# Routing weights of two feed-forward chunks spread by transfers instead of a product

### What does this kernel compute?

```python
def ffn(x):                                          # x: tokens x 128
    gates = softmax(x @ Wg.T); scores, inds = top_k(gates, 2)
    scores = scores / sum(scores)
    h = silu(x @ We_gate) * (x @ We_up)              # every expert
    y = sum over the two experts of scores * (h @ We_down)
    shared = silu(x @ Ws_gate.T) * (x @ Ws_up.T) @ Ws_down.T
    return y + sigmoid(x @ Wsg.T) * shared
x = x + 0.5 * ffn(layernorm(x))
x = x + attention(layernorm(x))
x = x + 0.5 * ffn(layernorm(x))
```

### What does the change do?

In chunks 2 and 3 of both stages the product with `sel` is left out. The weights, turned as float32, are stored to device memory (`cd`) and loaded back in broadcast form, each row to 64 partitions (or to 128 for the shared expert), in five pieces per chunk, by the queue of SyncE. `times_u` writes its result in place in PSUM, and `times_c` multiplies it by the loaded tile. The up product takes one of three banks, and in part of these blocks the gate product alternates between two. The routing of these chunks is placed some blocks earlier in the chunk before, and the out-projections of chunks 2 and 3 in the second stage are placed in other blocks. The two experts of a block are now `f` and `f + 8` instead of `2f` and `2f + 1`; the host orders the weights to match.

```diff
+SPREAD = (2, 3)
+SPREAD_USES = (0, 1)
+PIECES = ((0, 1), (1, 2), (2, 4), (4, 8))
+def u_bank(use, g):
+    if spread(use, g // NF):
+        return SPREAD_BANKS[(g - SPREAD[0] * NF) % len(SPREAD_BANKS)]
+    return U_BANKS[g % NF % 2]
+def g_bank(use, g):
+    first = SPREAD[0] * NF + (4 if use == 0 else 0)
+    extra_free = use in SPREAD_USES and g >= first and (use == 1 or g // NF == SPREAD[0])
+    return EXTRA_BANK if extra_free and g % 2 == 0 else G_BANK
+STATS_AT = ({2: 5, 3: 1}, {2: 7, 3: 7})
+SHIFT_AT = ({2: 6, 3: 2}, {2: 8, 3: 8})
+NORM_AT = (8, 9)
+COPY_X, LOW_X, LOGITS, COPY_LOGITS, TURN_LOGITS = (0, 1), (0, 1), (1, 2), (2, 3), (2, 3)
+ROUTE, EXPERTS, TANH, WEIGH, TURN_C = (3, 4), (3, 5), (4, 5), (5, 6), (7, 8)
...
+            def spread_weights(use, c):
+                sp.wait_ge(ffn_sems[use]["cT_ready"], c + 1)
+                sp.dma_start(cd[use, c, :, :], lgT[:]).then_inc(c_stored[use], 16)
+                sp.wait_ge(c_stored[use], (c - SPREAD[0] + 1) * 16)
+                for i, (lo, hi) in enumerate(PIECES):
+                    for half in range(2):
+                        sp.dma_start(c_tiles(use, c, lo, hi)[half * MH:(half + 1) * MH, :, :].rearrange("p f t -> p (f t)"),
+                                     cd[use, c, half * (NF - 2) + lo:half * (NF - 2) + hi, :].rearrange("f t -> (f t)")
+                                     .unsqueeze(0).broadcast_to([MH, (hi - lo) * CH])).then_inc(c_spread[use][c - SPREAD[0]][i], 16)
+                sp.wait_ge(ffn_sems[use]["h_ready"], SPREAD[0] * NF)
+                sp.dma_start(c_tiles(use, c, NF - 2, NF - 1).rearrange("p f t -> p (f t)"),
+                             cd[use, c, E:E + 1, :].broadcast_to([P, CH])).then_inc(c_spread[use][c - SPREAD[0]][len(PIECES)], 16)
+            spread_weights(0, 2)
             store_parts(0)
             sp.wait_ge(pads_loaded, 2 * 16)
             sp.wait_ge(parts_stored[0], STORES * 16)
             load_stack(0, 0, (0,))
+            spread_weights(0, 3)
             store_parts(1)
...
+            spread_weights(1, 2)
             for c in range(NCH - 1):
+                if c == NCH - 2:
+                    spread_weights(1, 3)
...
+                def evac_c(self, c):                      # ScalarE
+                    act.wait_ge(self.s["cT_psum"], c + 1)
+                    act.activation(lgT[:], ps[0:NR, FRONT_BANK, :], ACT.Copy).then_inc(self.s["cT_ready"], 1)
...
+                def turn_c(self, c):                      # TensorE
+                    pe.wait_ge(self.s["cp_ready"], c + 1)
+                    for t in range(TC):
+                        ins = pe.transpose(ps[0:NR, FRONT_BANK, t * P:(t + 1) * P], cf[:, t, :], ident[:])
+                    ins.then_inc(self.s["cT_psum"], 1)
                 def up(self, c, f, between=lambda: None):
                     s, g = self.s, c * NF + f
-                    ge(pe, s["sg_ready"], g)
-                    self.product(ps[:, G_BANK, :], wgh[:, f, :], wgl[:, f, :], c).then_inc(s["g_psum"], 1)
+                    ge(pe, s["sg_ready"], g if g_bank(self.use, g) == g_bank(self.use, g - 1) else g - 1)
+                    self.product(ps[:, g_bank(self.use, g), :], wgh[:, f, :], wgl[:, f, :], c).then_inc(s["g_psum"], 1)
                     between()
-                    ge(pe, s["su_done"], g - 1)
-                    self.product(ps[:, U_BANKS[f % 2], :], wuh[:, f, :], wul[:, f, :], c).then_inc(s["u_psum"], 1)
+                    if spread(self.use, c) and g - SPREAD[0] * NF >= len(U_BANKS):
+                        pe.wait_ge(s["h_ready"], g - 2)
+                    else:
+                        ge(pe, s["su_done"], g - 1)
+                    self.product(ps[:, u_bank(self.use, g), :], wuh[:, f, :], wul[:, f, :], c).then_inc(s["u_psum"], 1)
                 def weights(self, g):
-                    if g < 0:
+                    if g < 0 or spread(self.use, g // NF):
                         return
...
+                    if spread(self.use, g // NF):         # VectorE, times_u
+                        u = ps[:, u_bank(self.use, g), :]
+                        dve.tensor_tensor(u, u, sg[:, f % 2, :], ALU.mult).then_inc(s["su_done"], 1)
+                        return
...
+                    if spread(self.use, g // NF):         # VectorE, times_c
+                        c = g // NF
+                        lo = min(f, NF - 2)
+                        if f < NF - 2:
+                            dve.wait_ge(c_spread[self.use][c - SPREAD[0]][piece_of(f)], 2 * 16)
+                        else:
+                            dve.wait_ge(c_spread[self.use][c - SPREAD[0]][len(PIECES)], 16)
+                        dve.tensor_tensor(hidden(self.use, g), ps[:, u_bank(self.use, g), :], c_tiles(self.use, c, lo, lo + 1)[:, 0, :],
+                                          ALU.mult).then_inc(s["h_ready"], 1)
+                        return
```

More of the change, by code:

```diff
@@ L102 @@
 LAST_EXTRA_BANK = 4
+SPREAD_BANKS = (1, 2, 3)
 PROJ_BANKS = (1, 2, 3)
@@ L136 @@
 EARLY_AT = early_at()
+OUT_TURNS = {(0, 0): (2, 0, 2), (0, 2): (2, 2, 2), (0, 8): (3, 0, 2), (1, 0): (3, 2, 1), (1, 2): (3, 3, 1)}
+OUT_NORMS = {(0, 1): (2, 0, 2), (0, 3): (2, 2, 2), (0, 9): (3, 0, 2), (1, 1): (3, 2, 1), (1, 3): (3, 3, 1)}
+OUT_BACK = {(0, 4): 2, (1, 4): 3}
+OUT_COPY = {(0, 5): 2, (1, 5): 3}
+OUT_PROJECT = {(0, 6): 2, (1, 6): 3}
+OUT_ADD = {(0, 7): 2, (1, 7): 3}
 SECOND_Y = {(CB, 0): 0, (CB, 4): 1, (NCH - 1, 4): 2}
@@ L143, in first_lag, with spread, piece_of, turned_bank @@
     return 1 if use == 0 and c == 0 else 0
+SPREAD = (2, 3)
+SPREAD_USES = (0, 1)
+PIECES = ((0, 1), (1, 2), (2, 4), (4, 8))
+def spread(use, c):
+    return use in SPREAD_USES and c in SPREAD
+def piece_of(f):
+    return next(i for i, (lo, hi) in enumerate(PIECES) if lo <= f < hi)
+def turned_bank(use, c):
+    return (SIDE_BANK, EXTRA_BANK)[use] if spread(use, c + 1) and not spread(use, c) else FRONT_BANK
+def u_bank(use, g):
[11 more added lines that the diff above has]
+ROUTE, EXPERTS, TANH, WEIGH, TURN_C = (3, 4), (3, 5), (4, 5), (5, 6), (7, 8)
+def stats_at(use, c):
+    return STATS_AT[use][c + 2] if spread(use, c + 2) else 9
+def shift_at(use, c):
+    return SHIFT_AT[use][c + 2] if spread(use, c + 2) else -1
 def c_bank(use, g):
@@ L255, in macaron, with c_tiles @@
         TAIL = NCH * NF - 2
+        stacks4 = [v[:, 0:4].rearrange("p s c h t -> p (s c h t)").bitcast(F32).rearrange("p (f t) -> p f t", t=CH) for v in (Qs, Ks)]
+        stacks2 = [v[:, 4:6].rearrange("p s c h t -> p (s c h t)").bitcast(F32).rearrange("p (f t) -> p f t", t=CH) for v in (Qs, Ks)]
+        def c_tiles(use, c, lo, hi):
+            if lo == NF - 2:
+                return hid[:, 2 + c - SPREAD[0], :].unsqueeze(1)
+            if use == 1:
+                return stacks4[c - SPREAD[0]][:, lo:hi, :]
+            if c == SPREAD[0]:
+                return hid[:, 8 + lo:8 + hi, :]
+            return stacks2[lo // 4][:, lo % 4:(hi - 1) % 4 + 1, :]
         def hidden(use, g):
@@ L274, in macaron @@
         rows = nc.dram_tensor("rows", [2, B, CB, NQ, 2, GROUP, PAIRS, CH], BF16, kind="Internal").ap()
+        cd = nc.dram_tensor("cd", [2, NCH, NR, CH], F32, kind="Internal").ap()
         out_v = out.rearrange("(n p) d -> p n d", p=P)
@@ L306, in macaron @@
         ffn_sems = [{n: sem(f"{n}{k}") for n in FFN_SEMS} for k in range(2)]
+        c_stored = [sem(f"c_stored{k}") for k in range(2)]
+        c_spread = [[[sem(f"c_spread{k}{c}{i}") for i in range(len(PIECES) + 1)] for c in SPREAD] for k in range(2)]
         bqs_ready = sem("bqs_ready")
@@ L457, in _ @@
                                compare_op=ALU.not_equal, fill=1.0, base=0,
-                               pattern=[[-P // MH, E * MH // P], [-1, P // MH], [0, MH]], channel_multiplier=1)
+                               pattern=[[-1, E * MH // P], [-E * MH // P, P // MH], [0, MH]], channel_multiplier=1)
             step(pool.affine_select(out=sel[0:NR, E * MH // P:NF, :], in_=sel[0:NR, E * MH // P:NF, :],
@@ L492, in _ @@
                     low_h(s, c * NF + f - 2)
-                    if f == 0 and c + 1 < NCH:
+                    if f == 0 and c + 1 < NCH and not spread(0, c + 1):
                         front(s, c + 1)
+                    if f == shift_at(0, c):
+                        front(s, c + 2)
                     if c == 0 and f == 3:
@@ L521, in _ @@
                 for f in range(NF):
-                    if f == 0 and c + 1 < NCH:
+                    if f == 0 and c + 1 < NCH and not spread(1, c + 1):
                         front(s, c + 1)
+                    if f == shift_at(1, c):
+                        front(s, c + 2)
                     low_h(s, c * NF + f - 2)
@@ L545, in silu @@
                     ge(act, s["su_done"], g - 1)
-                    act.activation(sg[:, f % 2, :], ps[:, G_BANK, :], ACT.Silu).then_inc(s["sg_ready"], 1)
+                    act.activation(sg[:, f % 2, :], ps[:, g_bank(self.use, g), :], ACT.Silu).then_inc(s["sg_ready"], 1)
```

(96 more changed lines are left out.)

### What did one profiled run look like?

The page is one execution under the profiler, slowest core; times in us unless marked ns, Lnnn a source line. Parts: engine busy times, 40 slices in busy tenths (PEclk is TensorE's granted clock), DMA queues, the critical chain, the costliest instruction groups (busy, mean ns, idle before and its releaser), DMA issues.

```text
span 467.0 us, 8510 instructions
## 1 busy us (share of the span) xinstructions
PE 434.7 (93%) x3064; PEld 235.6 (50%) x3064; DVE 367.0 (79%) x770; ACT 314.9 (67%) x628; POOL 175.1 (37%) x189
## 2 busy tenths in 40 slices
PE   1989999999995899999999999999898999999996
PEld 0656666676562423232323232333436777767673
DVE  2958777778869899999999999998537686877753
ACT  5364667675553788888888888888796555464543
POOL 5165555544562503030303131313213454454553
PEclk9999999999996899999999999999999999999999
DMA  8730000321562140302020200000000000000000
GB/s 250 155 72 12 0 3 0 109 72 38 182 232 89 51 134 3 93 2 92 2 93 2 92 2 3 3 2 2 0 2 0 2 0 1 1 25 22 1 22 23
DMA packets 21598, 22.07 MB, mean 47 GB/s; under 512 B 2962, under 2 KB 17170, under 8 KB 21556
## 3 DMA queue, kind: packets, MB, share of 16 engines
q1 hardware_dynamic: 21556, 21.53, 15.4%
HBM read 11.74 MB, written 9.44 MB: 45 GB/s over the span
## 4 chain that ended last, share of the span: by engine, by line
PE 73%; DVE 11%; ACT 6%; issue 4%; POOL 3%; DMA 1%; POOLq 0%; DVEq 0%; ACTq 0%
PE ps L1002 15%; PE ps L988 11%; PE ps L775 7%; PE ps L955 7%; PE ps L777 6%; PE ps L776 6%; PE ps L842 3%; ACT pr L751 3%; PE ps L823 3%; PE ps L836 3%; PE ps L837 3%; PE ps L965 2%; POOL hl L476 2%; PE ps L894 2%; DVE pr L1211 1%
## 5 line engine op out<-in xcount | busy, mean ns | idle before, releaser
L751 ACT ACTIVATE pr<-ps 128x512 f32<-128x512 f32 (+2 forms) x320 | 154.1, 570 | 28.0 <-PE ps L988 26.5
L476 POOL TENSOR_TENSOR hl<-pr,hh 128x512 fp32r<-128x512 f32 x79 | 102.1, 1294 | 95.1 <-ACT hh L576 95.0
L1298 DVE TENSOR_REDUCE m<-ps 128x2 f32<-128x1024 f32 (+1 forms) x96 | 108.2, 1172 | 2.6 <-PE ps L965 0.9
L1201 DVE TENSOR_TENSOR pr<-ps,pr 128x512 f32<-128x512 f32 x80 | 55.1, 689 | 54.2 <-ACT pr L546 43.6
L515 POOL TENSOR_SCALAR_AFFINE_SELECT pr<-pr 128x512 f32<-128x512 f32 x64 | 41.5, 661 | 141.7 <-ACT pr L751 141.7
L546 ACT ACTIVATE pr<-ps 128x512 f32<-128x512 f32 x80 | 47.7, 597 | 66.0 <-PE ps L777 65.3
L988 PE MATMUL ps<-Qs,Ks 50*128 50x512 bf16 (+3 forms) x384 | 83.7, 331 | 2.8 <-ACT pr L751 2.2
L1002 PE MATMUL ps<-pr,Vs 128*9 128x512 f32 (+3 forms) x768 | 80.0, 489 | 0.9 <-POOL pr L515 0.9
L955 PE MATMUL ps<-Ks,Qs 48*128 48x512 bf16 (+3 forms) x384 | 73.5, 339 | 6.5 <-DVE m L1298 4.6
L988 PEld LDWEIGHTS ps<-Qs,Ks 50*128 50x128 bf16 x384 | 25.4, 94 | 77.9 <-ACT pr L751 69.0
L1211 DVE TENSOR_TENSOR pr<-ps,pr 128x512 f32<-128x512 f32 x80 | 54.3, 681 | 1.5 <-PE ps L823 0.7
(11 more groups left out here) (134 smaller groups left out, 632.0 us busy)
## 6 DMA issues: line engine op xcount, KB each, us to landing
rows<-oT SPq DMA_DIRECT2D x48, 128.0 KB
Qs<-rows SPq DMA_DIRECT2D x16, 256.0 KB, 3.6
Ks<-rows SPq DMA_DIRECT2D x16, 256.0 KB, 4.2
rows<-pads SPq DMA_DIRECT2D x2, 1024.0 KB, 11.2
x<-in_x SPq DMA_DIRECT2D x1, 768.0 KB, 10.4
out_dram<-x SPq DMA_DIRECT2D x3, 256.0 KB, 2.3
oT<-in_w_gate SPq DMA_DIRECT2D x1, 640.0 KB, 5.3
oT<-in_w_up SPq DMA_DIRECT2D x1, 640.0 KB, 6.6
```

Source lines behind the costliest of these rows:

```text
L476: pool.tensor_tensor(hl[:, g % 2, :], hidden(ffn_sems.index(s), g), hh[:, g % 2, :].bitcast(F32), ALU.subtract)\
L751: act.activation(pr[:, U % NPB, h:h + n, 0:w], ps[:, st_bank(i), 0:n * w].rearrange("k (h q) -> k h q", h=n), ACT.Exp)\
L1201: dve.tensor_tensor(su[:, g % 3, :], ps[:, U_BANKS[f % 2], :], sg[:, f % 2, :], ALU.mult).then_inc(s["su_done"], 1)
L1298: dve.reduce_max(old[:, pair:HQ:PAIRS], ps[:, banks[0]:banks[1] + 1, 0:w], AX.X).then_inc(a_done, 1)
```

### How long did it take before?

| | before |
|---|---|
| median of three runs | 469.38 us |
| profiled execution, its own time | 468.74 us |
| its span in the profile | 467.0 us |
| mean granted TensorE clock | 0.985 |
| TensorE busy | 434.7 us (93%) |
| VectorE busy | 367.0 us (79%) |
| ScalarE busy | 314.9 us (67%) |
| GpSimd busy | 175.1 us (37%) |
| moved by DMA | 22.07 MB |

### What was expected?

TensorE was taken to bound both feed-forward stages; 469.4 us less 9.2 for the dropped products and 0.3 more gave about 459.9 us, range 455.5 to 465.5, with attention untouched.

### What happened to the run time?

Change in run time: +0.76%.

| | before | after |
|---|---|---|
| median (17 runs each) | 469.87 us | 473.61 us |
| lowest and highest | 469.17, 472.11 us | 471.88, 475.52 us |
| ratio after to before | | 1.0076 (95% interval 1.0061 to 1.009) |
| profiled execution, its own time | 468.74 us | 475.52 us |
| its span | 467.0 us | 473.7 us |

A forecast was written before the change was run, and what follows sets the result against it.

The forecast's parts named there:

- The product's price: Feed-forward chunks 2 and 3, both stages: dropping the weight-spreading product saves TensorE 0.23 us per block, 40 slots, 9.2 us.
- at about 20 us it still fits a chunk shortened by 2.3 us: Feed-forward chunks: VectorE, keeping two multiplications per block, at about 20 us still fits a chunk 2.3 us shorter.
- up to 1 us more per stage: Border into the last chunk: with routing drawn forward, up to 1 us more gain per stage, partly eaten by bank waits.
- The named rival: Broadcast pieces land late, VectorE then TensorE wait; 4 us lost in each of four chunks, about 476 us; slower-by-over-1% chance 0.07.
- The estimate of 4 to 6 us for a store and the first piece: Added DMA in the feed-forward stages: storing the turned weights and loading the first broadcast piece takes 4 to 6 us.
- The room: Between turned weights and their first use: three blocks or more, about 7 us; transfers fit, narrowly in the second stage.

### Why was the prediction wrong?

The prediction was 459.9 us, 455.5 to 465.5; measured were 473.61 us, 0.76% above the kernel before, where 2% below was forecast.

**The product's price was nearly right.** It was put at 0.23 us for each of 40 blocks, 9.2 us. In the last chunk a block went from 2.31 to 2.10 us; at 0.21 us the gain over 40 blocks is an estimated 8.4 us, and it was spent elsewhere.

**The step that failed: "at about 20 us it still fits a chunk shortened by 2.3 us".** VectorE's load was judged by its sum over a chunk. The new schedule puts the routing of the next chunk at block 3, directly ahead of the sum of y and the statistics for attention at block 4, and from 78 to 96 us of the profile VectorE is busy 16.8 of 18 us, where it was busy 12.7 before. TensorE works only a few blocks behind it, so it ran dry: it waited 4.9 us in chunks 1 and 2 of the first stage, before 1.0 us. This crowding is the main cause of the measured outcome. With the sum and the statistics made for one tile of four, which cuts VectorE's work at block 4 by 1.18 us in each of two chunks, and nothing else changed, TensorE's waits fell by 2.4 us and the kernel took 470.11 us, ratio 1.0000 (0.9978 to 1.0023). That took away a part of the burst; a kernel without the burst was not run.

**The second failed step: routing drawn forward would bring "up to 1 us more per stage".** The sum had 0.3 us of gain for it. It cost. It is the price of the transfers: the weights have to be turned at block 7 or 8 so that a store and loads fit in, where the product took them in the next chunk. In the first stage the turn, the statistics that TensorE awaits at block 6 and the queue of SyncE left it little room in the placements tried. With the routing put behind the statistics, TensorE's wait for GpSimd's low part of the hidden rows, which had been the 4.9 us, fell to 2.5 us, but TensorE stood 3.7 us at the turn, and the time stayed at 473.85 us. With GpSimd's low part put ahead of the inverse root in its order it stood 5.1 us, mostly at the next thing that hangs on the same statistics (472.96 us). With the turn at block 9 the first stage's chunks 1 and 2 were back at the time of before, and TensorE waited 2.7 us for a stack whose transfers had been pushed back in the queue (472.96 us).

**The second stage loses too.** With the change in it alone, the kernel took 471.88 us, ratio 1.0042. TensorE waits 3.3 us in its chunks 0 and 1, where before it waited for nothing: the sum of the out-projection and the statistics of chunk 2 now stand ahead of the weights of chunk 1 on VectorE. The statistics taken one block later cut those waits to 2.2 us; that the rest has the same cause is argued from the trace and was not tried alone. Before the last chunk TensorE waits 1.1 us more for the weights.

**A part of VectorE's burst is small instructions that were held.** Beside GpSimd's subtraction, instructions that usually take 0.16 to 0.23 us took 1.2 to 1.3. On the way to TensorE's waits they make 1.0 us in chunk 2 of the first stage, 2.1 us in chunk 0 of the second and 1.1 us before the last chunk, an estimated 4.2 us of the 9.3 us waited in these places. They are part of what the prediction's sum over a chunk left out. With the statistics of the second stage one block later two of them took their usual 0.16 and 0.23 us, and the waits there fell by 1.1 us. How much they cost by themselves was not tried.

**The clock added to it.** In the profiled execution TensorE was busy 2.87 of 6 us from 90 to 96 us, and in the next 6.5 us the granted clock was 0.52, half of full speed (1.2 for 2.4 GHz): an estimated 3.1 us lost (6.5 x 0.48), and some 1.7 us more in chunk 1 (28 us at 0.94). The kernel before had 1.00 in both stages. The Trainium skill says in "TensorE: Matmul & The Clock Gate" (Part 1: The HAM clock gate) that an idle array falls to half rate and that this gate has just two levels; the stretch agrees, 0.52 after the 6 us in which TensorE was busy 2.87. The fall does not follow every stall. With a sixteenth of the bytes in the transfers the same 4.9 us of waits came with 1.00 in chunk 1 and 0.94 in chunk 2, and the two chunks took 64.7 us where they took 67.3; with GpSimd's order exchanged 5.1 us of waits came with 1.00 throughout. The changed kernel's runs spread from 471.88 to 475.52 us.

**The account of the profiled execution.** It is 6.7 us longer from the first chunk to the last block. Against an estimated 8.4 us saved stand 3.9 us more waiting in the first stage, 3.3 and 1.1 us in the second, an estimated 4.8 us of clock and 0.95 us between the stages, 14.05 us; some 1.0 us of moved work and small gaps are not attributed.

**The named rival was not it.** The prediction feared that pieces would land late. Loads of 128 KB took 3.1 us and loads of 256 KB 4.3 to 6.8 us, more than the transfers they were judged by (1.9 and 3.6 us). The estimate of 4 to 6 us for a store and the first piece held: SyncE waited up to 2.6 us for the store, and the piece took 3.1. The room was a little larger than written, as three blocks of a 26 us window over ten are 7.8 us and not 7. VectorE waited for no load, and with a sixteenth of the bytes the kernel took 474.11 us with the same 4.9 us of waits. The Trainium skill says in "SBUF — State Buffer" (SBUF: two separate sides) that engines and DMA reach this memory by separate ports and do not slow each other; the multiplication by the loaded tile agrees, 681 ns with all bytes and with a sixteenth.

### What carries over to other kernels?

Before moving a chain of small instructions forward, lay it beside what already stands in those blocks on the same engine, and count the engine's work block by block against the lead that its consumer has; a chunk's average hides a burst. Replacing a cheap operation by a transfer moves a deadline forward, and the price is paid where that earlier deadline meets others: TensorE's order, GpSimd's order, a DMA queue. If moving one wait lets the next take its place, look for the work that they share, and shrink it in a test: time given back one for one shows that the work was in the way.

### What was not expected of the hardware?

Instructions of VectorE on 4 to 68 columns, usually 0.16 to 0.23 us, took 1.2 to 1.3 us where GpSimd's subtraction ran beside them: the comparison at 88.72 us took 1.20 us next to one that began at 88.52 us, and the addition at 438.24 us 1.31 us next to one from 438.20 us. In the feed-forward stages the kernel before had two such instructions, of 1.20 and 1.21 us, and the changed kernel has seven. The instruction that halves the weights (128 x 4) never took over 0.17 us before and up to 1.26 us after. In chunk 2 of the first stage two such holds add about 2 us to VectorE's work, the first of them, 1.0 us, ahead of the statistics; what the kernel would be without them was not tried. The Trainium skill says in "SBUF — State Buffer" (SBUF: two separate sides) that VectorE and GpSimd share a pair of ports and that it "is an **exclusive lock**, not a bandwidth split"; the held instructions end with GpSimd's, as that says.
